# Extra products of a constant tile in TensorE's waits at three quantised layers

### Which function is being tuned?

```python
def bitnet_linear(x, W, b):
    w_scale = jnp.maximum(jnp.mean(jnp.abs(W)), 1e-05)
    qW = jnp.sign(W) * (jnp.abs(W) > 0.5 * w_scale).astype(W.dtype)
    i_scale = jnp.maximum(jnp.max(jnp.abs(x)), 1e-08) / 127.0
    qx = jnp.clip(jnp.round(x / i_scale), -128.0, 127.0)
    out = jnp.einsum('...i,oi->...o', qx, qW) * (w_scale * i_scale)
    return out + b
vis = bitnet_linear(dinov2_features, W_d2v, b_d2v)            # layer 0
image_embeds = bitnet_linear(vis, W_img, b_img)               # layer 1
kv = bitnet_linear(image_embeds, Wa, ba)                      # layer 2 (two Wa side by side)
```

### What was edited?

Thirty-four matmuls of `noff` by `noff` (128x128 by 128x512, bf16) are put in TensorE's program, in six places, and two waits. They write PSUM banks whose contents nobody needs at that point; nothing reads what they leave, and the next use of each bank starts afresh.

- Ahead of layer 0: a wait for the seventh of the eight pieces of the context's load (`ld_ctx[6]`), then 9 into bank 5.
- In layer 1, behind the `ft` products and ahead of the text transposes: a wait for the last evacuation of layer 0 (`ctx_ev`), then 5 into bank 3.
- In layer 2, ahead of `spread_max`: 12 into bank 7.
- Behind `spread_max` of layer 0: 3 into bank 5; of layer 1: 3 into bank 3.
- In layer 2 behind the `lin` products: 2 into bank 5.

```diff
             noff4 = noff[:, :].unsqueeze(1).broadcast_to([128, 4, 128])
+            def keep_busy(bank, n):
+
+                for _ in range(n):
+                    mm(PS[:, bank, :], noff[:, :], noff4)
+
+            pe.wait_ge(ld_ctx[6], 16)
+            keep_busy(5, 9)
             for layer in range(3):
...
                     mm(PS[:, 4, 128:256], A("wr"), nsinn, start=False).then_inc(s["ft_ps"], 1)
+                    pe.wait_ge(s["ctx_ev"], evacuated(0, NCH - 1))
+                    keep_busy(3, 5)
                     pe.wait_ge(s["casts"], 1)
...
+                if layer == 2:
+                    keep_busy(7, 12)
                 spread_max()
+                if layer < 2:
+                    keep_busy((5, 3)[layer], 3)
                 if layer == 2:
                     pe.wait_ge(s["ft_ok"], 1)
                     mm(PS[:, 6, 384:512], ft[:, 0, :], cosn, stop=False)
                     mm(PS[:, 6, 384:512], ft[:, 1, :], sinm, start=False).then_inc(s["lin_ps"], 1)
+                    keep_busy(5, 2)
```

### What does the profiler show before the change?

How to read it: one execution, slowest core, us unless ns; L and a number is a source line. 1 busy time by engine, 2 the same in 40 slices (tenths; PEclk the granted TensorE clock), 3 DMA queues, 4 the chain that set the end, 5 groups by cost and what they waited for, 6 DMA issues and landing times.

```text
span 356.3 us, 7810 instructions
## 1 busy us (share of the span) xinstructions
PE 280.6 (79%) x3060; PEld 170.3 (48%) x3061; DVE 236.2 (66%) x576; ACT 172.4 (48%) x311; POOL 56.0 (16%) x181
## 2 busy tenths in 40 slices
PE   0019494979997998699999996767999999858954
PEld 0003331536363777554445553254656666544742
DVE  4988599977879968449633445576567776265634
ACT  3769597765547555340100000537687877802430
POOL 3203030800000120110002002122122222102002
PEclk9999768799999999899999998788699999975975
DMA  6990000000004999591000000000000000000001
GB/s 169 242 378 8 1 2 0 1 3 2 0 4 84 210 219 238 158 368 20 0 0 0 0 2 0 1 0 2 3 4 5 6 4 6 4 2 1 4 2 29
DMA packets 6320, 19.41 MB, mean 54 GB/s; under 512 B 1156, under 2 KB 2692, under 8 KB 5252
## 3 DMA queue, kind: packets, MB, share of 16 engines
q1 hardware_dynamic: 6277, 18.82, 19.5%
HBM read 12.07 MB, written 0.26 MB: 35 GB/s over the span
## 4 chain that ended last, share of the span: by engine, by line
PE 60%; DVE 26%; ACT 8%; issue 3%; POOL 1%; DMA 1%; DVEq 0%; ACTq 0%
PE PS L1099 56%; DVE sm L743 3%; DVE sm L691 3%; DVE big L798 2%; ACT big L426 2%; PE PS L1288 2%; DVE w L901 2%; DVE sm L900 1%; DVE yq L749 1%; DVE yq L989 1%; DVE yq L807 1%; POOL rstd L322 1%; ACT sa L426 1%; DMA x<-x_in 1%; ACT xT L535 1%
## 5 line engine op out<-in xcount | busy, mean ns | idle before, releaser
L1053 DVE TENSOR_REDUCE sm<-PS 128x1 f32<-128x512 f32 x64 | 42.8, 689 | 23.4 <-PE PS L1099 21.3
L426 ACT ACTIVATE big<-PS,cols,sm 128x512 f32<-128x512 f32 (+1 forms) x40 | 33.0, 866 | 3.3 <-PE PS L1099 2.8
L591 ACT ACTIVATE yq<-PS,sm 128x512 f32<-128x512 f32 x44 | 29.8, 687 | 9.8 <-PE PS L1099 9.1
L322 POOL TENSOR_TENSOR rstd<-veps,mhalf 128x1 f32<-128x1 f32 x24 | 12.6, 549 | 134.5 <-DVE veps L626 134.5
L1099 PE MATMUL PS<-sa,w 128*32 128x36 f32 (+1 forms) x320 | 30.8, 280 | 2.4 <-ACT w L558 2.4
L1099 PE MATMUL PS<-yq 128*128 128x384 f32 x96 | 31.1, 486 | 0.0
L1099 PE MATMUL PS<-big,yq 96*128 96x512 f16 x64 | 25.9, 411 | 5.3 <-DVE sm L1053 2.8
L1099 PE MATMUL PS<-yq,big 99*128 99x128 f16 x256 | 26.2, 226 | 4.8 <-issue 2.0
L535 ACT COPY xT<-PS 128x512 f32<-128x512 f32 x5 | 2.9, 588 | 51.6 <-PE PS L1288 51.6
L1099 PE MATMUL PS<-diag,ones 128*128 128x128 f32 x14 | 4.3, 398 | 28.8 <-DVE diag L671 19.7
L1099 PE MATMUL PS<-yq,tern 128*128 128x512 f16 (+1 forms) x48 | 22.4, 468 | 4.5 <-issue 2.2
(11 more groups left out here) (246 smaller groups left out, 570.6 us busy)
## 6 DMA issues: line engine op xcount, KB each, us to landing
big<-yq SPq DMA_DIRECT2D x24, 256.0 KB, 5.2
cx<-ctx_in SPq DMA_DIRECT2D x8, 384.0 KB, 11.2
w<-w_in SPq DMA_DIRECT2D x9, 256.0 KB, 4.3
yq<-w_in SPq DMA_DIRECT2D x1, 2304.0 KB, 10.5
wa<-wa_in SPq DMA_DIRECT2D x1, 1156.0 KB, 18.6
sa<-wx_in SPq DMA_DIRECT2D x1, 768.0 KB, 14.7
rows<-rows_in SPq DMA_DIRECT2D x1, 580.0 KB, 16.3
tern<-rows_in SPq DMA_DIRECT2D x1, 512.0 KB, 8.9
```

The source lines that it names most:

```text
L322: pool.tensor_tensor(rstd[:, t:t + 1], veps[:, t:t + 1], mhalf[:, t:t + 1], ALU.pow)\
L426: return nc.scalar.activation(o, i, func, bias=bias, scale=scale, **kw)
L591: nc.scalar.activation(pt(i), PS[:, ST_BANK[i % 2], :], ACT.Exp, scale=s1(M_ES))\
L1053: V.tensor_reduce(s1(M_MX + i % 8), PS[:, S_BANK[i % 3], :], AX, ALU.max, negate=True)\
```

### How long did it take before?

| | us |
|---|---|
| median of 3 executions | 360.36 |
| lowest, highest | 357.14, 362.2 |
| the profiled execution, own time | 358.14 |
| its span, first to last instruction | 356.3 |

### What was expected?

TensorE's low clock after the three barriers' waits bounds where others wait for it; ACT and DVE bound most of the rest. 0.93 + 1.3 + 0.47 = 2.7 us off 359.5 gives 356.8 us, range 354.5 to 359.

### What happened to the run time?

New time over old: 0.994, so faster.

| | us |
|---|---|
| before, median of 20 executions | 359.66 (355.68 to 362.72) |
| changed, median of 20 executions | 357.33 (355.19 to 358.44) |
| ratio, 95% interval | 0.994 (0.9919 to 0.9962) |
| profiled execution, before and changed | 358.14 and 357.65 |

The change is worth 0.6%, about 2.2 us (1.4 to 2.9 by the interval); 356.8 us had been predicted, and a gain of 2.7. The profiled executions differ by 0.5 us only, so first the three layers, then the rest of the span.

A forecast was written before the change was run, and what follows sets the result against it.

The forecast's parts named there:

- Layer 0, the start: Layer 0: fills raise the clock before its products, so ACT's evacuations and all behind them come 0.93 us earlier.
- the end kept in the prediction: Layer 0's first `spread_max`: 0.49 instead of 0.80 us if the clock rises before 23.6, 0.31 more, outside the sum.
- Layer 1's barrier: From `qT` on, 15 matmuls run at the high clock instead of 2.97 us at the low one: gain 1.3 us.
- The rival of a fall there: Layer 1's barrier: the clock falls again in the wait, 1.4 us remain, total 358.1; chance 0.2.
- The Trainium skill's rule on transposes: Layer 1's barrier: transposes do not count like matmuls for the clock; by this rule the 1.3 us would be lost.
- Layer 1's products: Layer 1: products start at the high clock but DVE is busy 16.12 of 16.41 us, so the gain is 0.
- The 12 fills: Ahead of layer 2's `spread_max`: they end by 58.6, 1 us to spare, and cost nothing; `spread_max` already fast, gain 0.
- the price when late: Layer 2: at the low clock the 12 fills end 1.55 us late, total 361.0; chance 0.12.
- Layer 2's products: Layer 2: faster products remove DVE's only wait for TensorE, before 66.82: gain 0.47 us.
- The sum: Whole kernel: 0.93 + 1.3 + 0.47 = 2.7 us gained.
- The reference of 359.5 us: Time of the kernel before from which the gain is subtracted: the mean of four known executions.
- What the prediction left aside: Stages behind 80 us: they should only shift; changed low clock stretches there would make the total differ.

The follow-up runs named there:

- the late fills alone: Kernel before plus 85 fills in TensorE's waits behind 75 us, without the change's own 34: 352.76 us, ratio 0.9836.
- the run with 24 fills: The change with 24 instead of 12 fills ahead of layer 2's `spread_max`: 357.71 us, ratio 0.9995.
- the run with the late fills: The change plus 85 fills in TensorE's waits behind 75 us: 350.64 us, ratio 0.979.
- the root asked for later: The change, with DVE asking for POOL's root two steps later: 357.29 us, ratio 0.9887; with 85 fills behind 75 us as well, 349.04 us, ratio 0.9725.
- only the fills behind 310 us: The change plus, of the 85 fills behind 75 us, only the 41 behind 310 us: 355.22 us, ratio 0.9868.

### Why was the prediction right, and where it was not?

**Layer 0, the start: right in its mechanism, its size partly luck.** 0.93 us was forecast; ACT's row begins at 27.44 (27.47) and its weight sums come 0.97 us earlier than in the profile of the kernel before. But in three other profiles whose layer 0 is that of the kernel before they come at 37.53 to 37.82, since TensorE stayed slow for longer; against those the fills are worth 1.4 to 1.7 us. The nine fills began at 19.24 and ended in time. The level rose ahead of the first product; it wasn't in time for the first `spread_max`, and in the runs where it was, 0.31 us came on top, the end kept in the prediction (0.49 instead of 0.80 us).

**Layer 1's barrier: right.** 1.3 us forecast, 1.33 measured (2.97 to 1.64), with the level at 1.00 through the wait. The rival of a fall there didn't come true in any profile with this wait and its fills: from L434 to layer 1's maximum they all take 4.7 us, the kernels without 5.7 to 6.0. The Trainium skill's rule on transposes ("TensorE: Matmul & The Clock Gate", Part 4) can't be told apart here, as fills stand in the same wait. Nor does speak against it, as the prediction took it: 3.25 us of transposes at 1.00 prove little when 3.59 us without any matmul, 56.02 to 59.61, are at 1.00 as well.

**Layer 1's products: right**, 0: from layer 1's maximum to layer 2's it is 16.98 us before and 16.96 after.

**The 12 fills: no price, as forecast**, and the price when late was that worked out (0.74 us late with 24). They have a small worth that the prediction set at 0: `spread_max` of layer 2 ran at the high level in the earlier trace rows by chance; in the four other kernels without these fills, five profiles, it ran at the low one.

**Layer 2's products: wrong.** The step that failed is the one from "the only wait for TensorE in its whole row is 0.47 us before 66.82" to a gain of 0.47 us. The wait did go, but the next thing that was late there wasn't looked for: POOL's root, 0.06 us ahead of DVE's use of it in the kernel before. The term is 0 instead of 0.47 us: 16.57 us from layer 2's maximum to its end before and after. The wait was also one of that execution and not of the slow level: with the late fills alone it is absent although layer 2 begins slow. The prediction expected the level to hold, which it did not in the changed kernel; the run with 24 fills shows that this cost nothing.

**The sum** without that term is 2.2 us, and the interval's middle is 2.2; the marks have 2.35 at the end of layer 2. So near an agreement is luck in part: the same marks against the late fills alone, which leave the three layers as they were, give 2.9 to 3.0, and the later stages scatter by more than the difference. The reference of 359.5 us for the kernel before was near the 359.66 of 20 executions; going by the one profiled execution would have given 355.4, too low by 1.9.

**What the prediction left aside** was the larger matter. It said of the stages behind 80 us that the change puts nothing there and they would shift; they hold three times the gain (6.7 us, 357.33 to 350.64). (It read the low slices as beginning again at 223 us; slices 16 and 24, from 142 and 214 us on, are at 0.8 as well.) The Trainium skill, "TensorE: Matmul & The Clock Gate", Part 1, puts the penalty of the slow start at under 1% of a typical kernel's span. Layer 0's start agrees with that (0.9 to 1.7 us of 356). The figure can't be carried over to this kernel as a whole, where the level falls and rises many times: fills in the waits of the first three layers and the later stages together are worth 2.1% (0.979).

### What carries over to other kernels?

Matmuls of a constant into a bank that nobody needs cost nothing here while they ended before TensorE was called, and a stretch in which TensorE itself is on the path right behind a wait can get its time at the high clock for them: 2.97 us became 1.64. Fill where the chain of waits names TensorE behind an idle time, not where DVE or ACT is busy all through; and when a wait goes, look at what each operand behind it was waiting for, since the next one may be 0.06 us behind. A gain of 2 us in one stage can vanish in a single profile when later stages scatter by 4 us, so read it from marks inside the stage. And a term that comes from where the level fell or rose in one profile, like the 0.93 and the 0.47 us here, needs a second profile before it is trusted.

### What did the runs show of the hardware that was not expected?

- The granted clock of the window 25.88 to 29.46 is given as 1.00 while matmuls start 0.42 us apart; in the changed kernel the 9 fills at the start take 4.02 us, the slow pace as well. Up to the first recorded fall the pace is the better witness.
- Products of one constant by itself raise the level: products start 0.22 us apart from 25.94 on, with nothing but 12 fills and one `spread_max` between 19.24 and there.
- The same work of TensorE can end in either level. With 12 fills ahead of `spread_max` of layer 2, a wait of 1.69 us and the same products behind, the level fell in the changed kernel and in the run with the late fills (0.69 and 0.68 over the 5.4 us from `spread_max` on) and held at 1.00 with the root asked for later, with or without the late fills, and with only the fills behind 310 us. In the changed kernel it fell near 59.3, 2 us behind that wait.
